# Order of copies at batch and group changes, context load in parts, and last tile's ending in an fp32 cross-attention kernel

**Profiler page.** The page is one execution under the profiler, slowest core; times in us unless marked ns, Lnnn a source line. Parts: engine busy times, 40 slices in busy tenths (PEclk is TensorE's granted clock), DMA queues, the critical chain, the costliest instruction groups (busy, mean ns, idle before and its releaser), DMA issues.

```text
span 726.0 us, 10742 instructions
## 1 busy us (share of the span) xinstructions
PE 680.3 (94%) x3622; PEld 580.3 (80%) x3622; DVE 472.7 (65%) x914; ACT 294.8 (41%) x891; POOL 256.9 (35%) x249
## 2 busy tenths in 40 slices
PE   8999859899898998989988999999999999999993
PEld 6888748688686886868867888888888888888882
DVE  5777755356624665246644568888888888888644
ACT  4532232201213112131114566666666666666511
POOL 0223300222111221112242333366666666666644
PEclk9999969999999999999999999999999999999998
DMA  8965666223558336471153799342545254523311
GB/s 308 302 222 149 165 204 166 89 72 87 192 195 303 94 88 238 155 252 65 44 198 79 260 346 366 101 141 81 159 117 160 88 161 117 158 89 102 117 59 58
DMA packets 100886, 115.18 MB, mean 159 GB/s; under 512 B 41312, under 2 KB 75232, under 8 KB 100832
## 3 DMA queue, kind: packets, MB, share of 16 engines
q1 hardware_dynamic: 100832, 114.50, 48.5%
HBM read 68.33 MB, written 46.14 MB: 158 GB/s over the span
## 4 chain that ended last, share of the span: by engine, by line
PE 60%; issue 28%; POOL 7%; DVE 2%; DMA 2%; ACT 1%; POOLq 0%; SPq 0%; DVEq 0%; ACTq 0%
PE ps L518 17%; PE ps L519 17%; PE ps L520 17%; POOL h_t L1083 6%; PE ps L660 4%; PE ps L569 3%; DMA stage<-WkT 1%; POOL u_sb L1076 1%; DMA h_rows<-hn_sb 1%; DVE q_sb L825 1%; PE ps L601 0%; PE ps L581 0%; DVE h_t L815 0%; DVE hn_sb L792 0%; DVE z_sb L925 0%
## 5 line engine op out<-in xcount | busy, mean ns | idle before, releaser
L518 PE MATMUL ps<-act_hi,w_hi 128*128 128x512 f32 x256 | 107.1, 418 | 16.4 <-DVE q_sb L825 11.4
L1083 POOL TENSOR_TENSOR h_t<-pos,neg 128x512 f32<-128x512 f32 x32 | 47.5, 1485 | 195.8 <-DVE neg L809 191.7
L518 PE MATMUL ps<-wo_hi,cx_hi 128*128 128x512 f32 x256 | 104.5, 408 | 0.0
L519 PE MATMUL ps<-act_lo,w_hi 128*128 128x512 f32 x256 | 104.4, 408 | 0.0
L520 PE MATMUL ps<-act_hi,w_lo 128*128 128x512 f32 x256 | 104.3, 407 | 0.0
L1015 ACT ACTIVATE s_sb<-s_sb,s_min 128x64 f32<-128x64 f32 x256 | 86.2, 338 | 42.4 <-DVE s_min L851 42.4
L520 PE MATMUL ps<-wo_hi,cx_lo 128*128 128x512 f32 x256 | 100.2, 392 | 0.0
L519 PE MATMUL ps<-wo_lo,cx_hi 128*128 128x512 f32 x256 | 100.2, 391 | 0.0
L987 ACT ACTIVATE act_hi<-h_t 128x512 fp32r<-128x512 f32 x32 | 20.2, 632 | 185.7 <-DVE h_t L815 185.7
L1103 POOL TENSOR_TENSOR s_sb<-s_sb,s_min 128x256 f32<-128x256 f32 x64 | 39.4, 615 | 141.4 <-DVE s_min L851 141.4
L846 DVE SCALAR_TENSOR_TENSOR s_sb<-ps,mask_f 128x512 f32<-128x512 f32 x64 | 44.2, 691 | 53.6 <-PE ps L520 52.1
(11 more groups left out here) (110 smaller groups left out, 1578.9 us busy)
## 6 DMA issues: line engine op xcount, KB each, us to landing
q_cols<-q_sb SPq DMA_DIRECT2D x32, 512.0 KB, 4.6
qb<-q_cols SPq DMA_DIRECT2D x64, 256.0 KB, 3.5
x_sb<-xT SPq DMA_DIRECT2D x32, 256.0 KB, 2.9
h_rows<-hn_sb SPq DMA_DIRECT2D x32, 256.0 KB, 3.1
output_weights<-wo_sb SPq DMA_DIRECT2D x32, 256.0 KB, 2.6
z_sb<-h_rows SPq DMA_DIRECT2D x16, 512.0 KB, 4.1
out<-z_sb SPq DMA_DIRECT2D x16, 512.0 KB, 2.9
stage<-WkT SPq DMA_DIRECT2D x8, 512.0 KB, 7.5
```

The source lines that it names most:

```text
L518: pe.matmul(dst, lh, rh, start=(first and j == 0), stop=False)
L519: pe.matmul(dst, lh, rl, start=False, stop=False)
L1083: pool.tensor_tensor(h_t[m % 3][:], pos[m % 2][:], neg[m % 2][:], ALU.add).then_inc(sign_ready, 1)
```

**Starting point.**

| what | value |
|---|---|
| time before, median of 3 (range) | 729.38 us (728.18 to 730.46) |
| profiled execution, its own time | 727.83 us |
| span of its profile | 726.0 us |
| mean granted TensorE clock over the span | 0.972 |
| busy: PE, PEld, DVE, ACT, POOL | 94%, 80%, 65%, 41%, 35% |
| PE busy in 404 to 700 us (second phase) | 296.00 of 296 us, clock 1.00 |
| PE busy in 62 to 104 us | 36.51 of 42 us, clock 0.88 |
| PE busy in 104 to 150 us | 38.80 of 46 us, clock 0.93 |
| PE busy in 700 to 726 us | 14.69 of 26 us, clock 0.86 |

**Computes.**

```python
# x (4, 512, 1024), ctx (4, 64, 1024), float32
w = softmax(x @ router_W.T + router_b)                  # (4, 512, 8)
a_sum = sum over a of x @ lora_A[a].T                   # lora_A = ctx; (4, 512, 64)
upd = einsum('bsn,bsnh->bsh', w, a_sum @ lora_B[n].T)
h = nan_to_num(x + 0.5 * upd, nan=0, posinf=1e4, neginf=-1e4)
Q, K, V = h @ Wq.T + bq, ctx @ Wk.T + bk, ctx @ Wv.T + bv     # 32 heads of 32
attn = softmax(where(mask != 0, Q K^T / sqrt(32), -inf))
y = h + (attn V) @ Wo.T + bo
out = (y - mean(y)) / sqrt(var(y) + 1e-5) * ln_g + ln_b
```

**Patch.** The list of stages is reordered: around values and the first queries updates follow one chunk later; `expand` of the next batch moves ahead of or behind `query_out` of the first group; the last chunk's `select` before a batch change stands after `query_out` of the second group; rows and flushes of batch 0 and the other small stages move. VectorE's `flush` copies the rows before it makes the low part. In the last batch's first group the banks are copied in the order 2, 3, 0, 1. The context is loaded in three parts, each behind one weight block, and 15 warm matmuls stand ahead instead of 22. The last tile's normalisation, gain and shift are done by VectorE alone in two halves, each stored by itself.

```diff
-WARM = 22
+WARM = 15
+CTX_PARTS = (slice(0, 2), slice(2, 4), slice(4, 8))
...
+    def rows(i, c):
+        return [("rows", i, c), ("flush", i, c)]
+
     def up(i, c, *between):
         return ([("rows", i, c - 2)] if c >= 2 else []) + [("update", i, c)] + list(between) + [("select", i, c)]
 
-    out = [("context_in", 0)] + split("K", 0) + [("context_in", 1)] + split("K", 1) + [("keys", 0)] + split("K", 2)
-    out += [("adapter",), ("keys", 1)] + split("K", 3) + [("keys", 2)] + split("K", 4) + [("keys", 3)] + split("K", 5, 6)
-    out += split("B", 0, 1) + [("route", 0)] + split("B", 2, 3) + [("keys", 4)] + split("K", 7) + [("keys", 5)]
-    out += [("expand", 0, 0)] + split("V", 0) + [("keys", 6), ("keys", 7), ("keys_out",), ("expand", 0, 1)] + split("V", 1, 2)
-    for c in range(KC):
-        out += [("values", c)]
-        if c == KC - 1:
-            out += [("values_out",)] + split("Q", 3) + up(0, c)
-        else:
-            out += up(0, c, *(split("V", c + 3) if c + 3 < KC else split("Q", c + 3 - KC)))
+    out = split("K", 0) + [("context_in", 0), ("keys", 0)] + split("K", 1) + [("context_in", 1), ("keys", 1)]
+    out += split("K", 2) + [("context_in", 2), ("keys", 2)] + split("K", 3) + [("adapter",)]
+    out += split("K", 4) + [("keys", 3)] + split("K", 5, 6) + split("B", 0, 1) + [("route", 0)] + split("B", 2, 3)
+    out += [("keys", 4)] + split("K", 7) + [("keys", 5), ("expand", 0, 0)] + split("V", 0) + [("keys", 6), ("keys", 7), ("keys_out",)]
+    out += [("expand", 0, 1)] + split("V", 1, 2) + [("values", 0)] + split("V", 3)
+    for c in range(1, KC - 1):
+        out += [("values", c)] + up(0, c - 1, *(split("V", c + 3) if c + 3 < KC else split("Q", c + 3 - KC)))
+    out += [("values", KC - 1), ("values_out",)] + split("Q", 3) + up(0, 6, *split("Q", 4)) + up(0, 7, *split("Q", 5))
+
+    beside = {0: {1: rows(0, 6) + split("Q", 6), 2: [("turn", 0)] + split("Q", 7), 3: rows(0, 7) + [("turn", 1)],
+                  4: [("turn", 2), ("turn", 3)], 5: [("mask",), ("route", 1)], 6: split("Q", 2)}}
+    for i in range(1, NB):
+        beside[i] = {n: [("output_weight", KC * (i - 1) + n)] if i < NB - 1 else [] for n in range(KC)}
+        beside[i][0] += rows(i, 6)
+        beside[i][1] += rows(i, 7)
+        if i < NB - 1:
+            beside[i][2] += [("route", i + 1)]
+            beside[i][4] += [("expand", i + 1, 0)]
+            beside[i][6] += [("expand", i + 1, 1)]
     for i in range(NB):
         for n, k in enumerate(Q_FIRST if i == 0 else range(KC)):
-            out += [("query", i, 0, k)]
-            if i == 0 and (n < 4 or n == 5):
-                out += split("Q", Q_FIRST[n + 3 if n < 4 else KC - 1])
-            if n < 2:
-                out += [("rows", i, 6 + n), ("flush", i, 6 + n)]
-                if i == NB - 1 and n == 1:
-                    return out
-            if i == 0 and n < 4:
-                out += [("turn", n)]
-            if i == 0 and n == 4:
-                out += [("mask",)]
-            if n == (5 if i == 0 else 2):
-                out += [("route", i + 1)]
-            if n >= 6:
-                out += [("expand", i + 1, n - 6)]
-            if i in (1, 2):
-                out += [("output_weight", KC * (i - 1) + n)]
+            out += [("query", i, 0, k)] + beside[i].get(n, [])
+            if i == NB - 1 and n == 1:
+                return out
         out += [("query_out", i, 0)]
-        for k in range(KC):
-            out += [("query", i, 1, k)] + ([("query_out", i, 1)] if k == KC - 1 else []) + up(i + 1, k)
+        late = 1 if i == 0 else 0
+        if i == 0:
+            out += [("expand", 1, 0)]
+        for k in range(KC - 1):
+            out += [("query", i, 1, k)]
+            if k == 0 and i == 0:
+                out += [("expand", 1, 1)]
+            if k >= late:
+                out += up(i + 1, k - late)
+        held = out.pop()
+        out += [("query", i, 1, KC - 1), ("query_out", i, 1), held]
+        for c in range(KC - 1 - late, KC):
+            out += up(i + 1, c)
...
+def exits(i, g):
+
+    return (2, 3, 0, 1) if (i, g) == (NB - 1, 0) else (0, 1, 2, 3)
...
-            sp.dma_start(ctx_t[:], ctx_v).then_inc(ctx_in, 16)
             for n in range(3):
                 load_weight(n)
+                sp.dma_start(ctx_t[:, CTX_PARTS[n], :], ctx_v[:, CTX_PARTS[n], :]).then_inc(ctx_in[n], 16)
...
             def query_out(i, g):
-                for j in range(4):
-                    store_q(KC * i + 4 * g + j)
+                for place, j in enumerate(exits(i, g)):
+                    store_q(KC * i + 4 * g + j, KC * i + 4 * g + place)
...
             def store_out(n):
-                if n == TILES - 1:
-                    sp.wait_ge(out_ready, 2 * TILES - 1)
-                    sp.wait_ge(last_half, 2)
+                if n < TILES - 1:
+                    sp.wait_ge(out_ready, 2 * n + 2)
+                    sp.dma_start(out_v[n], z_sb[n % 4][:]).then_inc(out_stored[n % 4], 16)
                 else:
-                    sp.wait_ge(out_ready, 2 * n + 2)
-                sp.dma_start(out_v[n], z_sb[n % 4][:]).then_inc(out_stored[n % 4], 16)
+                    for half in range(2):
+                        cols = slice(half * HALF, (half + 1) * HALF)
+                        sp.wait_ge(last_out, half + 1)
+                        sp.dma_start(out_v[n, :, cols], z_sb[n % 4][:, cols]).then_inc(out_stored[n % 4], 16)
...
-                if k % 4 == 0:
-                    pe.wait_ge(ctxlo_done, k // 4 + 1)
+                if k in (0, 2, 4):
+                    pe.wait_ge(ctxlo_done, k // 2 + 1)
...
-                        pe.wait_ge(q_copied, ALL - 4 if n == 0 else ALL - 4 + j + 1)
+                        pe.wait_ge(q_copied, ALL - (8 if n == 0 else 4) + j + 1)
...
             def flush(i, c):
+                copy_h_rows(KC * i + c)
                 if c == KC - 2:
                     h_low(KC * i + KC - 1)
-                copy_h_rows(KC * i + c)
 
...
-            def newton(n):
+            def deviation(n):
                 dve.wait_ge(guess_done, n + 1)
                 dve.tensor_scalar(nudge[:], mv[:, 1:2], EPS, guess[:, 0:1], ALU.add, ALU.mult).then_inc(nudge_done, 1)
                 dve.wait_ge(nudge_done, 3 * n + 1)
...
                 dve.wait_ge(nudge_done, 3 * n + 3)
                 wait(dve, norm_done, n)
                 dve.tensor_tensor(rstd[:], nudge[:], guess[:], ALU.mult).then_inc(rstd_done, 1)
+
+            def newton(n):
+                if n == TILES - 1:
+                    return
+                deviation(n)
...
-            z = z_sb[3][:, HALF:]
+
+            halves = [slice(0, HALF), slice(HALF, H)]
             dve.wait_ge(gain_in, 32)
-            dve.wait_ge(norm_done, TILES)
-            dve.tensor_tensor(z, z, g_b[:, HALF:], ALU.mult).then_inc(last_half, 1)
-            dve.wait_ge(last_half, 1)
-            dve.tensor_tensor(z, z, lb_b[:, HALF:], ALU.add).then_inc(last_half, 1)
+            dve.wait_ge(ag_done, TILES)
+            for cols in halves:
+                dve.scalar_tensor_tensor(z_sb[3][:, cols], z_sb[3][:, cols], mv[:, 0:1], g_b[:, cols],
+                                         ALU.subtract, ALU.mult).then_inc(last_gain, 1)
+            deviation(TILES - 1)
+            dve.wait_ge(last_gain, 2)
+            dve.wait_ge(rstd_done, TILES)
+            for cols in halves:
+                dve.scalar_tensor_tensor(z_sb[3][:, cols], z_sb[3][:, cols], rstd[:, 0:1], lb_b[:, cols],
+                                         ALU.mult, ALU.add).then_inc(last_out, 1)
...
             def normalise(n):
                 z = z_sb[n % 4]
+                if n == TILES - 1:
+                    return
...
-                    if c == at_c and live(n, TILES) and (n, half) != (TILES - 1, 1):
+                    if c == at_c and live(n, TILES - 1):
```

More of the change, by code:

```diff
@@ L270, in xattn_kernel @@
         ident_set, ident_ready, warm_set = sem("ident_set"), sem("ident_ready"), sem("warm_set")
-        small_in, ctx_in, router_in, x_in = sem("small_in"), sem("ctx_in"), sem("router_in"), sem("x_in")
+        small_in, router_in, x_in = sem("small_in"), sem("router_in"), sem("x_in")
+        ctx_in = [sem(f"ctx_in{k}") for k in range(3)]
         stage_in = [sem(f"stage_in{k}") for k in range(4)]
@@ L304, in xattn_kernel @@
         rstd_done, offset_done, norm_done = sem("rstd_done"), sem("offset_done"), sem("norm_done")
-        gain_done, out_ready, last_half = sem("gain_done"), sem("out_ready"), sem("last_half")
+        gain_done, out_ready = sem("gain_done"), sem("out_ready")
+        last_gain, last_out = sem("last_gain"), sem("last_out")
         res_in = [sem(f"res_in{k}") for k in range(4)]
@@ L382, in flush, with store_q @@
                 store_h(KC * i + c)
-            def store_q(n):
-                sp.wait_ge(q_copied, n + 1)
+            def store_q(n, place):
+                sp.wait_ge(q_copied, place + 1)
```

(22 more changed lines are left out.)

**Forecast.** From 10 to 404 us TensorE was taken to bound the kernel, except for waits on VectorE's copies. Gains of 24 + 7 + 1.5 + 3 = 35.5 us, less a few for new waits, gave 32 us: 697 us, range 686 to 712.

**Effect.** Change in run time: -2.9%.

| what | before | changed |
|---|---|---|
| median (range, executions) | 728.78 us (727.64 to 730.46, 4) | 707.83 us (707.11 to 709.77, 4) |
| profiled execution, own time / span | 727.83 / 726.0 us | 709.77 / 708.0 us |
| mean granted clock in the profile | 0.972 | 0.977 |

The ratio is 0.9712, 95% interval 0.9686 to 0.9737: 21 us faster. The profiled execution of the changed kernel is the slowest of its four; the traces differ by 18.0 us.

The account below looks back on a forecast made before the run.

Parts of the forecast that it names:

- batch changes: With select held until after query_out and row copy before h_low: copy about 3 us earlier, 2.99 and 0.4 us waits go.
- the waits: TensorE waiting for VectorE's hidden-row, query and value copies, 10 to 404 us: of about 30 us, 24 go.
- waits that form anew: New waits, since the queue of copies stays as long: a few us taken off the 35.5 us sum.
- Batch 0: After the values, two updates instead of one cover the value copies, whose waits were 5.1 us.
- Group changes: expand copies no longer stand ahead of the query copies, which frees most of 11.4 us of waits.
- Start: First real matmul, at 10.35, some 3 us earlier; load of x then bounds the router's matmuls: 1.5 us gained.
- End: Last tile: the 1.8 us gain pass and its like go, two short passes overlap ScalarE's logarithm: 3 us off.
- Clock: Matmuls after long gaps run at the lower clock; of about 20 us lost over 726 us, 7 come back.
- The way to the other side: Batch 0's lagging updates and held selects starve TensorE each batch: all 32 us and 3 more lost, 732 us; slower 0.02.

**Why the prediction was right in direction and range, and its sum too large.**

**Main cause.** The kernel became 21 us faster (728.8 to 707.8 us) because the batch changes were reordered: the four query copies of the second group now come before the select of chunk 6, which stood ahead of them, so they and update 7 behind them run earlier; and the row copy comes before the low part. With these two edits undone in the full change the kernel took 720.2 us, 12 to 14 us more. With only group and batch changes put on the old kernel it took 707.6 us, against 723.9 us with the group changes alone, which are thus worth 5.5 us. This was the step that the prediction argued in most detail, at about 3.4 us of waits (2.99 and 0.4) for a batch change, of which there are three. It measured 12 to 16 us in all, for other waits shrank with it and matmuls at the lower clock come on top: from the group changes alone to group and batch changes, both on the old kernel, the waits for row and query copies fell from 22.1 to 10.5 us, 9.5 us of this at the three batch changes, and (1 - clock) x span fell from 17.3 to 14.1 us. The held select was not run alone: with only the order inside `flush` undone the full change took 712.3 us, 4.5 us more by the ratios, so the select's part is some 9 us by difference.

**The forecast.** 697 us with a range of 686 to 712 was given, and 707.8 measured: the side and the range held, the gain was 21 us and not 32. The term that was too large is the waits. Of 30.2 us of waits for row, query and value copies 24 were to go; 11.2 went, to 19.0 us. Waits at other places grew by 5.5 us, where the prediction had set 3.5 us aside for waits that form anew. So all waits fell by 5.7 us and not by 20.5. The other terms held: TensorE's busy time fell by 9.2 us (680.3 to 671.1) and the end by 3.3 us, and with the waits these make up the 18.0 us between the two traces, to 0.2 us. The other 3 us to the medians' 21 lie within the spread of the executions: the traced one of the changed kernel is its slowest.

**Batch 0 is where most of the waits stayed.** The prediction said that two updates in place of one would cover the value copies, and counted these waits among the 24 us that go. The old kernel's waits there were 3.95 and 1.11 us for value copies and 0.43 and 4.27 us for row copies, 9.8 us; the changed kernel has one of 10.9. The second update covered nothing: it stands behind transposes, for which TensorE needs a row copy that VectorE makes only behind all four value copies, and the last two of these wait 2.74 and 0.56 us, behind ScalarE's halves, which wait for stores to land. So it could not run while VectorE's order stayed the same. With just that row copy moved ahead of the value copies the kernel took 706.9 us: waits of 2.2, 0.5, 0.3 and 4.0 us, 7.0 in all, came in place of the 10.9. At the first batch change this kernel was 3.7 us ahead, and at the end of the trace 2.7 us, for waits for query loads had grown. So the misplaced copy is about a third of these waits, and for the rest VectorE's whole queue has fallen behind: one chunk takes it 6.3 us (79.65 to 85.99 between two selects) and TensorE 5.9 (75.90 to 81.83). Of the 6.3 us it stands idle 1.2, waiting for GpSimd's pass of the `signs` step, which takes 2.2 us here and 1.28 us in the later batches. What a shorter chain would give was not run.

**A wait that was not foreseen.** The diff puts the output-weight stages ahead of the row copies in batches 1 and 2. Nothing in the prediction named it. It made a wait of 6.4 us at the first batch change, and eleven matmuls at a granted clock of 0.50 behind it. With the stages put back behind the row copies the kernel took 702.6 us, 5.5 us less than the full change.

**Group changes: right that the waits go, half right on why.** The prediction held that the `expand` copies stood ahead of the query copies. In the old kernel they did, but an output-weight half stood between them:

```profile
225.82 1.09 ACT L976 ACTIVATE u_hi<-ps 128x512 fp32r<-128x512 f32 x2 [1.36 <-PE ps L581]
...
226.79 0.63 ACT L1008 ACTIVATE wo_sb<-wo_raw 128x512 fp32r<-128x512 f32 x1
227.31 2.43 ACT L993 ACTIVATE q_sb<-ps,bq_c 128x512 fp32r<-128x512 f32 x4
```

With the group changes alone put on the old kernel, group changes in batches 1 and 2 still waited 3.18 and 1.63 us (2.89 each before), for that half now waited 1.65 and 1.02 us for its load, with the query copies behind it. In the full change the half does not wait for its load and TensorE's waits are 0.16 us each. So the same move that took these waits made the 6.4 us one. In batch 0, where there is no output weight, moving `expand` behind the query copies did remove the 2.29 us wait.

**Start.** Predicted: the first real matmul some 3 us earlier and 1.5 us kept. The first came at 7.16 instead of 10.35, and the router's matmuls of batch 0 at 18.48 instead of 21.35, so the load of x did not hold them back as foreseen. Waits of 1.32 and 1.03 us that the old trace does not have follow by 45 us, on GpSimd's product and on a weight split, so 0.5 us of 2.9 is left; behind the values of batch 0 that is gone too, and the router's matmuls of batch 1 start at 122.8 in the changed trace and 122.65 in the old one.

**End.** Predicted 3 us off the last tile's ending. From the last tile's moments to the end of the span it was 9.8 us and is 6.5, so 3.3.

**Clock.** Predicted 7 us back. The mean granted clock in the profiles went from 0.972 over 726 us to 0.977 over 708 us, (1 - clock) x span from 20.3 to 16.3 us, or 4 us; with the other three executions of the changed kernel, at 0.979 to 0.984, it is 5 to 9 us. Read from busy time it is nearer the 7: of the 9.2 us that TensorE was busy less, seven warm matmuls fewer are 1.3, and the rest is the same matmuls in 7.9 us less. The long gaps that remained kept the lower clock: 1.2 of 2.4 GHz, a matmul pitch of 0.43 us for 0.23, stood behind both new waits (from 97.2 to 101.4 and from 199.2 to 203.8).

**The way to the other side** that the prediction named, TensorE starved by late updates in every batch, came true in batch 0 alone, for the updates moved there left 10.9 us of waits where the old order had 9.8.

The Trainium skill, page PSUM — Partial Sum Buffer, section Engine vs sequencer instructions, says that the queues of ScalarE, VectorE and GpSimd are strict first-in, first-out. The trace agrees, and both new waits come from the order of the list: VectorE stands idle for 4.13 us ahead of the output-weight half at 196.62 while select 7, the last operation before it, ended at 192.5; with the stages put back behind the row copies TensorE's wait there was 1.55 us.

**What to carry to other kernels.**

When stages are reordered, follow the one instruction that the bottleneck engine waits for, and read what stands ahead of it on its own engine, above all anything that itself waits for a transfer. Giving the bottleneck more work around such a point did not help here (9.8 us of waits became 10.9); moving the awaited copy helps as far as its engine has slack, and here 12 to 16 us came from two such moves. A stage that is moved out of one queue's way lands in another's: price both places (6.4 us at one against 1.6 us at each of two here). One long wait also cost more than several short ones: with the 6.4 us wait traded for short ones TensorE's waits fell by 1.6 us in all, and the kernel's time by 5.5 us.

**What the runs showed of the hardware.**

VectorE's pass over two SBUF operands is slowed by GpSimd beside it. In the old last tile the gain pass of 128x512 took 1.78 us on VectorE while GpSimd's own, started 0.02 us earlier, took 1.26; the new kernel's passes of the same size, with GpSimd idle, took 1.42 us for two. GpSimd loses time in the same way when VectorE is first. In batch 0 of the changed kernel the pass at 83.70 started 0.16 us behind VectorE's subtraction of two SBUF tiles, and took 2.18 us; in a later batch, without one beside it, it took 1.28:

```profile
83.54 1.22 DVE L743 TENSOR_TENSOR w_lo<-stage,w_hi 128x1024 fp32r<-128x1024 f32 x1
83.70 2.18 POOL L1116 TENSOR_TENSOR h_t<-pos,neg 128x512 f32<-128x512 f32 x1 [4.16 <-DVE neg L828]
...
264.01 1.28 POOL L1116 TENSOR_TENSOR h_t<-pos,neg 128x512 f32<-128x512 f32 x1 [4.70 <-DVE neg L828]
```

VectorE's next select, at 85.99, waits for this pass.

The Trainium skill, page SBUF — State Buffer, section SBUF: two separate sides, says that a VectorE operation with two SBUF inputs and a GpSimd operation that reads SBUF take their shared ports in turn, the loser being blocked for the whole instruction. The trace agrees in size: the 1.78 us are GpSimd's 1.26 and about 0.5 more, and half of the 1.42 us is 0.7 for a pass alone.

At the start of the second phase TensorE waits for the transfer queue. In the chain of waits of the changed kernel it issues from 361.3 to 389.2 us with no pause over 0.35 us, most issues taking 0.4 to 0.6 us and the longest 1.56 us, and the query loads stand behind them. TensorE's waits for these loads are 2.8 us in the changed kernel, 4.5 us with the output weights behind the row copies, 5.5 us with the row copy of block 4 ahead of the value copies, and 5.7 us with the order inside `flush` undone. The last of these reached the second phase 3.5 us later than the changed kernel, and the two before it earlier, so it is not shown that the waits grow because the first phase ends sooner. What sets them apart, and whether fewer issues there would give the time back, stays open.
